# Cross-attention and stream mixing on one core: y of batches 10 to 13 is made after the last batch, from x_pre stored transposed

**Profiler page.** The page is one execution under the profiler, slowest core; times in us unless marked ns, Lnnn a source line. Parts: engine busy times, 40 slices in busy tenths (PEclk is TensorE's granted clock), DMA queues, the critical chain, the costliest instruction groups (busy, mean ns, idle before and its releaser), DMA issues.

```text
span 2560.8 us, 35404 instructions
## 1 busy us (share of the span) xinstructions
PE 2421.1 (95%) x12042; PEld 1919.9 (75%) x12042; DVE 1729.0 (68%) x4111; ACT 1180.8 (46%) x2491; POOL 1092.7 (43%) x1107
## 2 busy tenths in 40 slices
PE   7999999999999999999999999999999999899876
PEld 6888878887878778787877778777778877777522
DVE  4454567676767557776776567667687757986687
ACT  4444444445354454545444454544445344453334
POOL 1535536172635427263543616245272532622510
PEclk9999999999999999999999999999999999999889
DMA  7113221313123432312213253343302333231175
GB/s 237 55 62 99 74 96 56 107 40 103 63 71 96 127 119 83 114 62 71 95 67 99 80 153 93 121 141 98 126 34 85 98 114 109 69 96 35 33 222 170
DMA packets 193375, 247.79 MB, mean 97 GB/s; under 512 B 40620, under 2 KB 106924, under 8 KB 193196
## 3 DMA queue, kind: packets, MB, share of 16 engines
q1 hardware_dynamic: 193196, 245.53, 30.4%
HBM read 174.88 MB, written 70.60 MB: 96 GB/s over the span
## 4 chain that ended last, share of the span: by engine, by line
PE 58%; DVE 19%; POOL 10%; issue 8%; ACT 3%; SPq 1%; DMA 1%; POOLq 0%; DVEq 0%; ACTq 0%
PE kc_bank L663 15%; PE big L722 7%; PE tb L764 4%; PE big L637 3%; PE tb L649 3%; PE big L639 3%; PE big L638 3%; PE tb L775 3%; POOL x_tr L1566 3%; DVE stats L919 3%; PE big L696 2%; PE big L698 2%; PE big L697 2%; POOL q_sb L1546 2%; PE tb L707 2%
## 5 line engine op out<-in xcount | busy, mean ns | idle before, releaser
L1270 ACT COPY turned<-tb 128x512 f32<-128x512 f32 x512 | 298.4, 586 | 751.0 <-PE tb L707 480.2
L722 PE MATMUL big<-merged,turned 128*128 128x256 f32 x2048 | 491.8, 383 | 30.6 <-ACT turned L1270 20.5
L663 PE MATMUL kc_bank<-ctxt,turned 128*128 128x256 f32 x2048 | 480.3, 381 | 3.0 <-DMA ctxt<-in_ctx_t 3.0
L722 PEld LDWEIGHTS big<-merged,turned 128*128 128x128 f32 x2048 | 384.4, 190 | 102.1 <-DVE on L1010 15.5
L663 PEld LDWEIGHTS kc_bank<-ctxt,turned 128*128 128x128 f32 x2048 | 375.0, 191 | 55.1 <-issue 9.1
L1521 POOL TENSOR_TENSOR in_l<-x_sb,in_h 128x512 fp32r<-128x512 f32 x128 | 167.5, 1336 | 581.8 <-ACT in_h L1310 581.5
L1546 POOL TENSOR_TENSOR q_sb<-q_sb,qsum 128x1024 f32<-128x1024 f32 x128 | 243.5, 1903 | 272.3 <-DVE qsum L1001 272.3
L1010 DVE SCALAR_TENSOR_TENSOR on<-big,nrm,g_rows 128x256 f32<-128x256 f32 x256 | 111.9, 479 | 221.4 <-POOL nrm L1559 221.1
L637 PE MATMUL big<-in_h,wk_h 128*128 128x512 f32 x512 | 238.5, 466 | 15.6 <-DVE in_l L851 10.1
L696 PE MATMUL big<-wq_h,in_h 128*128 128x512 f32 x512 | 236.3, 462 | 13.0 <-DVE q_sb L989 12.5
L979 DVE TENSOR_REDUCE qmax<-big 128x8 f32<-128x512 f32 x256 | 176.3, 689 | 96.1 <-PE big L698 91.6
(11 more groups left out here) (156 smaller groups left out, 4388.5 us busy)
## 6 DMA issues: line engine op xcount, KB each, us to landing
mix_ld<-streams SPq DMA_DIRECT2D x147, 240.0 KB
ctxt<-in_ctx_t SPq DMA_DIRECT2D x64, 512.0 KB, 4.1
x_sb<-in_x SPq DMA_DIRECT2D x64, 512.0 KB, 6.2
x_tr<-in_x_t SPq DMA_DIRECT2D x64, 512.0 KB, 6.7
stage<-in_ctx SPq DMA_DIRECT2D x60, 512.0 KB, 4.1
streams<-x_sb SPq DMA_DIRECT2D x56, 512.0 KB, 3.1
out<-mix_out SPq DMA_DIRECT2D x147, 192.0 KB, 2.2
streams<-y_sb SPq DMA_DIRECT2D x28, 256.0 KB, 2.1
```

Of the source, the lines that this page charges most:

```text
L663: t = nc.tensor.matmul(kc_bank[:, 0:C], turned[n % 3][:, j * P:(j + 1) * P], ctxt[:, nt, :], start=nt == 0, stop=nt == NT - 1)
L722: t = nc.tensor.matmul(big[2 + p % 2][:, half], turned[n % 3][:, dt * P:(dt + 1) * P], merged[:, dt, :], start=dt == 0, stop=dt == DT - 1)
L1270: nc.scalar.copy(turned[k % 3][:], tb[n % 2][:]).then_inc(s_tba, 1)
```

**Starting point.**

| | before |
|---|---|
| median of 3 runs | 2563.99 us |
| the profiled execution, its span | 2562.54 us, 2560.8 us |
| TensorE (PE) busy | 2421.1 us, 95% |
| VectorE (DVE) busy | 1729.0 us, 68% |
| ScalarE (ACT) busy | 1180.8 us, 46% |
| GpSimd (POOL) busy | 1092.7 us, 43% |
| transfers | 247.79 MB, mean 97 GB/s |

**Reference program.**

```python
x = x + xattn(layernorm(x), ctx, ctx, Wq, Wk, Wv, Wo, bo, g)       # 16 x 256 x 2048
x = x + ffn(layernorm(x), ...)
# ffn, per token of 2048 = 4 streams of 512:
H_res = (1 - s) * I + s * sinkhorn_log(x_norm @ W_res.T + base, 50 iterations, tau=0.1)   # 4 x 4; s = sigmoid(gate)
H_pre = softmax(x_norm @ W_pre.T + base)                           # 4
H_post = softmax(x_norm @ W_post.T + base)                         # 4
x_pre = einsum('btnc,btn->btc', x_streams, H_pre)                  # 512
y = x_pre @ W_branch                                               # 512 x 512
x_mixed = einsum('btij,btjc->btic', H_res, x_streams)
ffn = x_mixed + einsum('btc,btn->btnc', y, H_post)
...
```

**Patch.** For batches 10 to 13 (`LATE`) the multiplication with W_branch is no longer made in the next batch's key places. There the transposed x_pre is stored to a new array `pre_rows`; behind the last batch eight transfers bring it back into `x_tr`, and the eight y are made between the Sinkhorn pieces 1, 3, 16, 20, 36, 40, 56 and 60 of the tail, evicted into the second half of `stage` and stored to `streams`. The fourth group's iteration is spread over places that end with Q 18 of the last batch; before they ended with Q 13.

```diff
+    LATE = range(FIRST[-2], FIRST[-2] + GROUPS[-2])
...
-        free = [place for place in order_of_places[starts[gr]:starts[gr + 1] - (8 if gr < LAST - 1 else STEPS - 14)]
+        free = [place for place in order_of_places[starts[gr]:starts[gr + 1] - 8]
...
+    late_at = {at: (b, ct) for k, b in enumerate(LATE) for ct, at in enumerate(((1, 3), (16, 20), (36, 40), (56, 60))[k])}
+    put(TAIL, "late loads", LATE[0])
     for n in range(SINK):
+        if n in late_at:
+            put(TAIL, "late y", *late_at[n])
...
-            return y_sb[ct][:] if b + 1 < NB else stage[ct][:, 0, :]
+            return stage[ct][:, 0, :] if b + 1 == NB else stage[ct][:, 1, :] if b in LATE else y_sb[ct][:]
+        def late_t(b, ct):
+            n = late_n(b, ct)
+            return x_tr[:, 2 * n:2 * n + 2, :].rearrange("p a c -> p (a c)")
...
+                    elif task[0] == "y" and task[3] == 5 and task[1] in LATE:
+                        b, ct = task[1:3]
+                        w.wait_ge(s_tba, SCALAR_READS["pre", b, ct])
+                        nc.sync.dma_start(pre_rows[b * C + ct * P:b * C + (ct + 1) * P], pre_t[:]).then_inc(s_prest[ct], 16)
+                    elif task[0] == "late loads":
+                        w.wait_ge(s_ret, NB * PAIRS)
+                        for ct in range(CT):
+                            w.wait_ge(s_prest[ct], len(LATE) * 16)
+                        for b in LATE:
+                            for ct in range(CT):
+                                nc.sync.dma_start(late_t(b, ct), pre_rows[b * C + ct * P:b * C + (ct + 1) * P]).then_inc(
+                                    s_late[late_n(b, ct)], 16)
-                    elif task[0] == "y" and task[3] == 5 and task[1] < OWN_FIRST:
+                    elif task[0] == "late y" or task[0] == "y" and task[3] == 5 and task[1] < OWN_FIRST:
...
-                    elif task[0] == "y" and task[3] == 5:
+                    elif task[0] == "late y" or task[0] == "y" and task[3] == 5 and task[1] not in LATE:
                         b, ct = task[1:3]
                         bank = take_tb("y", b, ct)
                         w.wait_ge(s_small[9], 16)
-                        w.wait_ge(s_tba, SCALAR_READS["pre", b, ct])
+                        if b in LATE:
+                            w.wait_ge(s_late[late_n(b, ct)], 16)
+                            source = late_t(b, ct)
+                        else:
+                            w.wait_ge(s_tba, SCALAR_READS["pre", b, ct])
+                            source = pre_t[:]
                         for k in range(KT):
-                            t = nc.tensor.matmul(bank[:], pre_t[:, k * P:(k + 1) * P], wb[:, k, :], start=k == 0,
+                            t = nc.tensor.matmul(bank[:], source[:, k * P:(k + 1) * P], wb[:, k, :], start=k == 0,
                                                  stop=k == KT - 1)
...
+                for i in range(CT):
+                    w.wait_ge(s_prest[i], min(max(b - LATE[0] + (i < ct), 0), len(LATE)) * 16)
                 nc.scalar.copy(pre_t[:], tb[n % 2][:]).then_inc(s_tba, 1)
```

More of the change, by code:

```diff
@@ L34, in wait_ge, with xattn_ffn @@
             self.engine.wait_ge(sem, value)
-def xattn_ffn(nc, x, ctx, ctx_t, x_t, wq_t, wk_t, wv_t, wo_t, bo, g, w_maps_t, base, gate, w_branch, streams, coef_rows, bias_rows, out):
+def xattn_ffn(nc, x, ctx, ctx_t, x_t, wq_t, wk_t, wv_t, wo_t, bo, g, w_maps_t, base, gate, w_branch, streams, coef_rows, bias_rows,
+              pre_rows, out):
     NB, C, N = x.shape
@@ L263, in xattn_ffn @@
         s_yst = [sem(f"s_yst{i}") for i in range(CT)]
+        s_prest = [sem(f"s_prest{i}") for i in range(CT)]
+        s_late = [sem(f"s_late{i}") for i in range(len(LATE) * CT)]
         s_out = [sem(f"s_out{i}") for i in range(2)]
@@ L424, in y_of, with late_n @@
         def y_of(b, ct):
-            return y_sb[ct][:] if b + 1 < NB else stage[ct][:, 0, :]
+            return stage[ct][:, 0, :] if b + 1 == NB else stage[ct][:, 1, :] if b in LATE else y_sb[ct][:]
+        def late_n(b, ct):
+            return (b - LATE[0]) * CT + ct
+        def late_t(b, ct):
+            n = late_n(b, ct)
+            return x_tr[:, 2 * n:2 * n + 2, :].rearrange("p a c -> p (a c)")
         def kl_count(b, dt, i):
@@ L517, in behind @@
                         load_ctx(task[1], task[2])
-                    elif task[0] == "y" and task[3] == 5 and task[1] < OWN_FIRST:
+                    elif task[0] == "y" and task[3] == 5 and task[1] in LATE:
[11 more added lines that the diff above has]
+                    elif task[0] == "late y" or task[0] == "y" and task[3] == 5 and task[1] < OWN_FIRST:
                         b, ct = task[1:3]
                         w.wait_ge(s_tba, SCALAR_READS["y", b, ct])
-                        nc.sync.dma_start(streams[b * C + ct * P:b * C + (ct + 1) * P, STREAMS, :], y_sb[ct][:]).then_inc(
+                        nc.sync.dma_start(streams[b * C + ct * P:b * C + (ct + 1) * P, STREAMS, :], y_of(b, ct)).then_inc(
                             s_yst[ct], 16)
@@ L1328, in y_out @@
                 if b:
-                    w.wait_ge(s_yst[ct], min(b, OWN_FIRST) * 16)
+                    w.wait_ge(s_yst[ct], (b if b <= LATE[-1] else LATE[0]) * 16)
                 nc.scalar.copy(y_of(b, ct), tb[n % 2][:]).then_inc(s_tba, 1)
@@ L1664 @@
     for name, dims in (("streams", (tokens, STREAMS + 1, cols)), ("coef_rows", (tokens, STREAMS + 1, STREAMS)),
-                       ("bias_rows", (tokens, STREAMS))):
+                       ("bias_rows", (tokens, STREAMS)), ("pre_rows", (tokens, cols))):
         aps.append(nc.dram_tensor(name, dims, F32, kind="Internal").ap())
```

**Outcome.** The edit hardly moved the run time (-0.46%).

| | before | after |
|---|---|---|
| median | 2563.1 us (8 runs) | 2550.22 us (8 runs) |
| ratio | | 0.9954, 95% interval 0.9945 to 0.9962 |
| span of the profiled execution | 2560.8 us | 2545.9 us |

A forecast was written before the change was run, and what follows sets the result against it. The prediction took TensorE to set the pace in the key places of batches 11 to 14 and full transfers to limit the tail's mixing; -26 + 10.5 = about -15.5 us gave 2548.5 us, range 2534 to 2562.

The forecast's parts named there:

- The eight y free 8 x 3.44 us on TensorE, 26 us of it counted: Key places of batches 11 to 14: removing eight y frees 27.5 us of TensorE, counted as 26 because small waits fill in.
- The longer spread of the fourth group's iteration gives nothing: Five more query steps relieve VectorE before but load it in the last queries' wind-down: nothing in sum.
- The tail grows by 10.5 us: Tail: 8.7 us for 2.1 MB of y stores in a full queue, 2 us for TensorE's y; some 10.5 us come back.
- The late loads mostly fit into the nearly empty slices before 2437 us: Start of the tail: the change's 2 MB of late loads mostly fit where transfers were nearly idle.
- The other side: Tail: late loads, y and store waits delay ScalarE, then VectorE's iteration; ends about 2573 us; slower by over 0.3%: chance 0.12.
- The sum, -15.5 us: Whole kernel: -26 us before the tail plus 10.5 us in it, about -15.5 us, giving 2548.5 us.

**Why the prediction was right, and where a step of it missed.**

The kernel went from 2563.1 to 2550.22 us (ratio 0.9954, 0.9945 to 0.9962). Stretches are told here between "last returns", the last of the small matmuls on TensorE that end a batch's query steps; the tail goes from that of batch 15 to the first piece of the own work on ScalarE. **The main cause is that the eight multiplications that make y of batches 10 to 13 left a stretch where TensorE sets the pace: with this part of the change alone, batches 11 to 15 took 26.6 us less (792.9 to 766.3 us).** In the tail the same work costs TensorE as much, but the tail grew only by about 16 us (108.8 to 124.5).

- *The eight y free 8 x 3.44 us on TensorE, 26 us of it counted.* Right: 26.6 us. The prediction read the last batch's key stretch, 39.39 of 40 us; in those of batches 11 to 13, where six of the y stood, TensorE was busy 39.2 to 40.0 of 40 us, and these batches became 6.8, 7.9 and 6.7 us shorter, where two y are 6.9 us. In batch 14, with 36.8 to 37.5 of 40 us, it was 5.2 us. The evictions of these y left with them, which no run tells apart.
- *The longer spread of the fourth group's iteration gives nothing, as relief before Q 13 is paid for behind it.* Wrong. Made alone it took the kernel from 2565.53 to 2561.75 us (ratio 0.9985, 0.9977 to 0.9994): 2.3 us in the last batch, 1.8 in those before. (The 1.8 us are no more than two executions differ by; the interval of the ratio is what shows the gain.) VectorE was busy 33.73 of 40 us while the pieces ran beside the queries, and 23.30 of 40 us in the stretch behind it, which received them. In the last batch TensorE's waits for VectorE fell from 7.6 to 4.9 us; those for ScalarE fell as well and those for GpSimd rose, 14.7 to 12.1 us in all. That relief where an engine is near full and load where it isn't do not cancel fits this, but it is an argument.
- *The tail grows by 10.5 us, of which 8.7 are stores in a full transfer queue and 2 are TensorE's* (together 10.7). The size was too small and the split was wrong. The tail grew from 108.8 to 124.5 us, by 15.7. With the stores of the late y left out of the tail (and no tile waiting for them) it took 127.3 us: the stores cost nothing that shows. With one matmul of four in each late y it took 113.2 us: 20.6 us of TensorE are 11.3 us of tail, 0.55 us for each, and 27.5 x 0.55 = 15.1 us (an estimate from that run) is about the whole. (By the ratios of all runs they are 14.6 us, 0.7 for each, so the price lies between the two; one execution of each gave the marks.) The prediction had read 29.88 of 40 us as room on TensorE and nearly full transfers as the limit. But a load follows only when an earlier tile has been mixed, and TensorE, in its order, mixes no tile while it makes a y. In the first 79 us of the tail the transfers were not at their limit: they ran at 198 GB/s in the kernel before, at 201 in the changed one, and at 239 with one matmul of four in each late y. In that time 28 tiles were evicted in place of 37, and behind it a tile took 1.8 us, against 1.9 before, so nine tiles were about 16 us that could not be made up.
- *The late loads mostly fit into the nearly empty slices before 2437 us.* The row read there begins at 2420 and not at 2430 us, so those slices end at 2427. The loads did fit: with the same loads and one matmul of four in each late y, the first tile of the tail was evicted 7.1 us after the last return, against 7.0 us in the kernel before.
- *The other side, that waits pass through ScalarE to the iteration on VectorE.* The path is there, the size was not. In both kernels the chain of waits goes from an eviction of a mix tile to a logarithm on ScalarE and from there through the iteration on VectorE to the own work: at 88.2 us of the tail before, at 103.9 after, with 20.6 us behind it in both. But the late logarithms (12.6 us of VectorE's waits) are not what costs: with those functions taken ahead of the evictions on ScalarE the two large waits (3.5 and 7.2 us) fell to 0.7 and 0.4, one of 14.6 us came behind them, and the ratio was 0.9952. What is late is the mixing, whose evictions stand ahead of the logarithms.
- *The sum, -15.5 us.* By spans it was -14.9, by the ratio -11.8. Before the tail the gain was 33.0 us by the marks, 7 more than counted (4.1 us of it show with the spread alone), and the tail cost 5 us more than counted. That these two errors cancelled is luck.

The Trainium skill, "Perfetto Trace Analysis", section "Identifying the Most-Contended Engine", would have TensorE's headroom judged by the FLOPs that it does against its peak and by the busy share of its weight loads, not by that of its matmuls. In this tail the weight loads and the matmuls say opposite things: between 2400 and 2480 us of the changed kernel the weight loads are busy 23.7 of 80 us, the matmuls 67.8. The run with one matmul of four speaks for the matmuls: 20.6 us less of them shortened the tail by 11.3 us. These are f32 matmuls of 512 columns, long beside their weight loads (about 592 and 190 ns of record).

Two links stay open. The first is why the price of a y does not depend on its place. With the y spread over the whole tail (and not stored) it took 126.3 us, against 127.3 with the y in its first half, so it is not their crowding. That the two banks and the four tiles loaded ahead are too few to bridge 3.5 us is an argument from the program; no run has more banks or loads ahead.

The second is what holds the mixing to 1.8 us a tile behind the y. A tile's 432 KB at 245 GB/s are that long. But ScalarE evicts the tiles into two buffers in turn, and in the chain of waits of the changed kernel from 2480 to 2490 us an eviction (0.59 us) and the landing of a store (2.73 to 2.84 us) alternate: 3.4 us for two tiles, 1.7 us a tile, near enough the same. No run has a third buffer, so the full transfers are not shown to be the limit.

**What to carry to other kernels.**

Work that left stretches where its engine was 98% busy or more came back one for one; price where it goes to by what stands still meanwhile, not by the engine's spare share. When each transfer waits for an in-order consumer, an added task can cost through the transfers that it holds up, even if it moves no byte. Where it can be had, spread side work so that it ends where its engine has room, rather than packing it in front of the last busy stretch.

**What the runs showed that was not expected.**

- The tail of the kernel before had TensorE at 75%, VectorE at 84% and the transfers at 77% between 2440 and 2480 us, none of them full, and yet in the tail of the changed kernel 20.6 us of TensorE work made 11.3 us.
- Behind the late y the transfers ran at a steady 243 to 254 GB/s, and nine tiles could not be made up in the 45 us that were left.
- The two deepest dips of the transfers in the tail of the changed kernel, 14 and 85 GB/s, fall where a late y stands right behind one of the last batch's own y and TensorE mixes nothing for 6.9 us. No run moves the two apart without other edits.
- A wait was a symptom: taking VectorE's two longest waits for ScalarE away (3.5 and 7.2 us) left the ratio at 0.9952, and a wait of 14.6 us stood behind them.
- Letting one part of an iteration end five query steps later, with no instruction added or taken away, was worth 3.8 us of 2565 (ratio 0.9985).
